# The routed FFN of the second last batch is put off by a turn like the others and stands behind the last scans

## The edit

Batch 6 is treated as batches 0 to 5 are: in turn 6 its routing and scatter stand where theirs stand, and its slot load, FFN and gather stand in turn 7, behind the scans of batch 7. The scattering of batch 7 comes ahead of the FFN of batch 6 in that turn's schedule. The output of batch 5 alone is finished beside the scans of turn 7, and the outputs of batches 6 and 7 in the last stage. Four waits are adapted.

```diff
-        LAST_LATE = NB - 3
+        LAST_LATE = NB - 2
@@ outs
-            if i < NB - 1:
+            if i < NB:
                 return (i - 2,) if i >= 2 else ()
-            return (NB - 3, NB - 2) if i == NB - 1 else (NB - 1,)
+            return (NB - 2, NB - 1)
@@ tensor engine, c_in
                                 if b + 1 < NB:
                                     pe.wait_ge(sems["clip_done"], raised("clip_done", b + 1, 4))
                                 else:
-                                    need_rows(pe, "put_done", b)
+                                    need_rows(pe, "put_done", b - 1)
@@ tensor engine, c_delta
-                        done = b if b == NB - 1 else b - 1
+                        done = b - 1
@@ tensor engine, d_slots_turn
-                    if b <= LAST_LATE:
+                    if b + 2 < NB:
                         pe.wait_ge(sems["yB_done"], raised("yB_done", b + 2, 1))
```

## What the kernel has to compute

```python
x = (8, 1024, 128) float32                       # 8 batches of 1024 tokens
x = layernorm(x + attn0(x))                      # A: angular scores against 512 keys, mixed with q_weight
x = layernorm(x + ffn0(x))                       # B: 8 experts, top 2, all computed, gated
x = layernorm(x + attn1(x))                      # C: conv, silu, 2 x 16 scans over the 1024 tokens, gate, W_out
x = layernorm(x + ffn1(x))                       # D: routed, top 1, capacity 1024 / 8 = 128

# ffn1
gates = softmax(x @ Wg); expert = argmax(gates); pos = cumsum(one_hot(expert)) - 1
keep = pos < capacity                            # a token goes to slot (expert, pos)
out = gate * (gelu(slots @ W1[e]) @ W2[e])       # fetched back from its slot
```

## Where the time went without the edit

| | |
|---|---|
| median of three runs | 1665.66 us (1662.32 to 1666.2) |
| profiled execution, its own time | 1668.04 us |
| its span, mean granted TensorE clock | 1666.3 us, 0.867 |
| TensorE (PE) busy | 77% |
| VectorE (DVE) busy | 78% |
| ScalarE (ACT) busy | 61% |
| GpSimd (POOL) busy | 47% |
| chain that ended last | PE 38%, issue 26%, DVE 24%, ACT 6%, POOL 3%, DMA 1% |

### One profiled run, no edit

How to read it: one execution, slowest core, us unless ns; L and a number is a source line. 1 busy time by engine, 2 the same in 40 slices (tenths; PEclk the granted TensorE clock), 3 DMA queues, 4 the chain that set the end, 5 groups by cost and what they waited for, 6 DMA issues and landing times.

```text
span 1666.3 us, 16085 instructions
## 1 busy us (share of the span) xinstructions
PE 1277.2 (77%) x5036; PEld 668.3 (40%) x5036; DVE 1303.2 (78%) x2428; ACT 1016.5 (61%) x1360; POOL 777.7 (47%) x476
## 2 busy tenths in 40 slices
PE   3289589858988888898888888888888886865633
PEld 1233343335325622482247423652257224641223
DVE  2533869996998799979998899979997996339821
ACT  3525766685667757686668666775767562464312
POOL 2001036823683458626663659165844573343311
PEclk9679779987999889997999799979998897877756
DMA  8000000001000100010000100010001000100001
GB/s 211 13 0 1 0 13 1 0 1 38 0 1 1 49 2 26 1 39 12 26 1 21 30 0 26 1 50 1 26 1 36 3 26 0 50 26 13 13 25 38
DMA packets 53334, 34.13 MB, mean 20 GB/s; under 512 B 7145, under 2 KB 50072, under 8 KB 53248
## 3 DMA queue, kind: packets, MB, share of 16 engines
q1 hardware_dynamic: 49152, 25.05, 5.3%
q0 software_dynamic: 4096, 8.05, 1.7%
HBM read 20.32 MB, written 13.11 MB: 20 GB/s over the span
## 4 chain that ended last, share of the span: by engine, by line
PE 38%; issue 26%; DVE 24%; ACT 6%; POOL 3%; DMA 1%; DVEq 0%; SPq 0%; POOLq 0%; ACTq 0%
PE PS L1323 7%; DVE wide L1034 5%; PE PS L1344 5%; PE PS L1468 3%; PE PS L1513 3%; PE PS L1500 3%; DVE bst L943 3%; PE PS L1391 3%; PE PS L1314 3%; DVE hidden L1104 2%; DVE wide L1163 2%; PE PS L1571 2%; PE PS L1353 2%; PE PS L1558 2%; PE PS L1519 1%
## 5 line engine op out<-in xcount | busy, mean ns | idle before, releaser
L1034 DVE TENSOR_TENSOR_SCAN wide<-wide,PS 128x1024 f32<-128x1024 f32 x256 | 583.8, 2280 | 46.6 <-PE PS L1353 39.0
L587 POOL TENSOR_TENSOR XS<-XS,wide 128x1024 f32<-128x1024 f32 x242 | 483.1, 1996 | 229.8 <-DVE clear_of L1045 222.2
L1323 PE MATMUL PS<-XT,w1b_s 128*128 128x512 f32 x512 | 311.1, 693 | 10.9 <-ACT hidden L766 10.9
L724 ACT ACTIVATE wide<-DT,nega 128x1024 f32<-128x1024 f32 x256 | 290.6, 1140 | 31.8 <-DVE wide L1034 29.2
L1344 PE MATMUL PS<-hidden,w2b_s 128*128 128x512 f32 x512 | 271.2, 612 | 10.1 <-DVE hidden L1104 9.8
L766 ACT ACTIVATE hidden<-PS,b_s 128x512 f32<-128x512 f32 x256 | 174.3, 682 | 156.7 <-DVE hidden L1104 91.3
L1104 DVE TENSOR_TENSOR hidden<-hidden,PS 128x512 f32<-128x512 f32 x256 | 168.2, 665 | 46.0 <-PE PS L1331 43.9
L1344 PEld LDWEIGHTS PS<-hidden,w2b_s 128*128 128x128 f32 x512 | 95.6, 193 | 132.6 <-issue 109.5
L1353 PE MATMUL PS<-bs3T,sel_bs 48*128 48x512 bf16 x512 | 109.8, 432 | 49.2 <-DVE wide L1034 47.3
L1323 PEld LDWEIGHTS PS<-XT,w1b_s 128*128 128x128 f32 x512 | 85.5, 203 | 88.2 <-issue 72.9
L629 POOL TENSOR_TENSOR DT<-DT,hidden 128x1024 f32<-128x1024 f32 x16 | 37.5, 2342 | 175.0 <-DVE bs L1254 155.7
(11 more groups left out here) (197 smaller groups left out, 2171.7 us busy)
## 6 DMA issues: line engine op xcount, KB each, us to landing
X<-_attn_hidden_states_dram SPq DMA_DIRECT2D x8, 512.0 KB, 4.1
XD<-slot_x SPq DMA_DIRECT2D x8, 512.0 KB, 4.9
slot_y<-Y SPq DMA_DIRECT2D x8, 512.0 KB, 3.2
out_dram<-Y SPq DMA_DIRECT2D x7, 512.0 KB, 3.5
w1d_s<-in_L_ffn_W_dram SPq DMA_DIRECT2D x1, 2048.0 KB
w2d_s<-in_L_ffn_W_dram SPq DMA_DIRECT2D x8, 256.0 KB
w1b_s<-in_L_ffn_W_dram SPq DMA_DIRECT2D x1, 1024.0 KB
w2b_s<-in_L_ffn_W_dram SPq DMA_DIRECT2D x8, 128.0 KB
```

The costliest lines, as they stand in the source:

```text
L587: g.tensor_tensor(out=YX[:, d, :], in0=YX[:, d, :], in1=HS[:, k % N_H, :], op=ALU.add)\
L724: s.activation(dA[:, k % N_A, :], DT[:, d, :], ACT.Exp, scale=nega[:, d, n_:n_ + 1])\
L1034: v.tensor_tensor_scan(HS[:, k % N_H, :], dA[:, k % N_A, :], flat(PS[:, bank:bank + 2, :]), 0.0, ALU.mult, ALU.add)\
L1323: m.matmul(PS[:, Z0 + j % 2, :], w1b_s[:, e, f * P:(f + 1) * P], XT1[:, h * CH:(h + 1) * CH], start=True, stop=True).then_inc(sems["z_ps_d ...
```

## Forecast, written ahead of the run

The prediction took one serial chain between the scans of batches 6 and 7 as the bound, with DVE the limit beside the last scans: 1665.7 - 24 - 4 + 3, about 1640 us; with gathers 1639, range 1629 to 1651.

## Timing with the edit

The edit saved 1.3% of the run time.

| | before | after |
|---|---|---|
| median | 1663.99 us (1660.78 to 1666.2, 4 runs) | 1642.02 us (1641.44 to 1642.67, 4 runs) |
| ratio, 95% interval | | 0.9874 (0.9857 to 0.9891) |
| span of the profiled execution | 1666.3 us | 1640.8 us |
| granted TensorE clock, mean | 0.867 | 0.873 |

The change is faster, by 22 us in the medians and by 25.5 us between the two profiled executions.

A forecast was written before the change was run, and what follows sets the result against it.

The forecast's parts named there:

- the hole at the end: End of turn 7: TensorE free from the positions until batch 7's slots; batch 6's FFN, about 17 us, fills it almost exactly.
- The serial stretch gives 24 us: Turn 6, ahead of batch 7's scans: 26 us goes, 13 is exposed, 11 is won by the earlier projection; about 24 us earlier.
- The 13 us for what stays exposed: Turn 6, behind batch 5's FFN: batch 6's routing 5.85 us, silu and token copy, table load; about 13 us exposed.
- The early projection: Turn 6: the projection no longer waits for routing and starts 13 us earlier, less 2 us for a turn.
- the turn that was to cost 2 us: Turn 6: one turn ahead of the FFN gives back 2 us of the projection's 13 us earlier start.
- DVE finishes one output less beside the last scans, 4 us: Beside batch 7's scans: DVE, the limit there, is spared two groups of 1.11 us and statistics; about 4 us saved.
- The last turn costs 3 us: End of turn 7: batch 6's store stands in the queue just before batch 7's slot load; 3 us charged.
- Gathers that leave GpSimd's path give 1 or 2 us more: Ahead of batch 7's first scan: gathers leaving GpSimd's path may save 1 or 2 us more.
- The way to the other side: Turns 6 and 7: exposed routing limits the gain to 10 us, batch 6's FFN delays batch 7's load 17; about 1673 us.

## Looking back

### Why the prediction was right, and where its terms were off

The main cause: the slot load and the FFN of batch 6 left the serial stretch of turn 6, in which the kernel waited for them alone, for a hole of turn 7 behind which the kernel waited anyway. The step sizes of batch 7 start 68.3 us after the output sum of batch 6 in the kernel before and 39.4 us after it in the kernel after: 28.9 us were won there, more than the 25.5 us by which the traces differ in all; the stages behind it gave a little back. With the FFN's move alone, the routing left in its old place, that distance was 45.9 us (an estimated 48 at the clock of the kernel before) and the kernel took 1644.5 us, against 1642 for the whole change; the intervals of the two overlap. With the new order of turn 6 alone it was 75.6 us and the kernel took 1670.5 us, slower than before (ratio 1.0057).

The prediction was 1639 us with a range of 1629 to 1651; 1642.0 was measured. The place of the gain and the hole at the end were foreseen rightly. That the number came so close is partly luck: the serial stretch gave 4.9 us more than its term, and the scans and the gathers about 5 to 6 us less than theirs.

- *The serial stretch gives 24 us.* Right in mechanism, too small: 28.9. The 13 us for what stays exposed (table load, silu, copy, logits, ranking) measured 14.2. The early projection was put at 13 us less 2 for a turn; the end of the FFN of batch 5 moved 17 us forward. The projection itself started 14.8 us earlier and took 7.1 us instead of 9.6, and the turn that was to cost 2 us took 0.9. The stretch ran at 1.00 of 2.4 GHz, where with the routing's gaps it had a mean of 0.80. The Trainium skill, "TensorE: Matmul & The Clock Gate", section "What's actually happening", says that the throttled state is the default and that activity releases it; the trace agrees, 0.80 with the routing's gaps and 1.00 without them.
- *DVE finishes one output less beside the last scans, 4 us.* This term failed: nothing was gained. From the first to the last of the 32 scans it is 86.43 us before and 86.71 after. The output that left did cost 3.6 us there (three scan distances above 2.43). In its place came: the scatter of batch 6, which stands on GpSimd between the two step-size adds and holds a scan back by 1.7 us; the gate of batch 6 between two scans, 0.55 us; and one DVE instruction of the remaining output that took 2.09 us instead of 0.34, 1.7 us. Moving the scatter behind the second add took the first of these away (4.14 us back to 2.40) and 1.4 us off the scans. The last stays when the scatter moves. It goes with GpSimd: the instruction started 0.10 us after an add of GpSimd (L587, 2.04 us) had started and ended 0.15 us after that add. The same shows in the earlier turns, where in each of the traces ten instructions of this line started 0.42 us into such an add of 2.00 us and took 1.72 us. In the kernel before no such instruction of turn 7 met an add. The prediction looked at what DVE lost and not at what moved in beside it.
- *The last turn costs 3 us.* Right: from the end of the scans' gate to the end of the kernel it was 87.1 us before and 90.2 after. It is about the sum of larger pieces: the slot load of batch 7 waits for the end of the FFN of batch 6 and its store, 4.8 us, and lands 0.9 us later; the output projection behind the scans takes 0.8 us more, at clock 0.60 instead of 0.71; against it the scatter took 2 us less and the FFN of batch 7 1.3 us less, at clock 0.85 instead of 0.80. That last piece was not forecast, and it is not bound to the shorter wait: with the FFN's move alone it took 20.8 us behind the same 6 us gap. With that load put ahead of the store the kernel took 1629.7 us, 12.6 us less than the change. That the FFN of 17 us fills a hole is shown by taking it out of the hole: placed ahead of the positions and the scatter, the kernel took 1648.9 us, 6.7 us more than the change by the medians and 9.8 by the traces.
- *Gathers that leave GpSimd's path give 1 or 2 us more.* They left, and nothing came of it. Before, they held the first step-size add until 1.9 us after the last write of the scan coefficients; after, the add waits for that write itself, and the matmuls ahead of it ran at clock 0.86 instead of 0.93; just before them TensorE was busy for 4.0 of 14.1 us, beside silu and routing, where it had the FFN before. From the start of the step sizes to the add it is 14.1 us before and 14.4 after.
- *The way to the other side*, 1673 us, was that routing stays exposed so that only 10 us are won in turn 6, and that the FFN doesn't fit behind the scatter; it needed both halves. Routing did stay exposed (14.2 us with silu), but the end of the FFN of batch 5 came 17 us earlier; the FFN of batch 6 did fit.

By traces the stages add up to the difference of the spans, 25.5 us: 0.2 up to the output sum of batch 6, 28.9 to the step sizes, -0.3 to the first step-size add, -0.3 to the end of the scans' gate, -3.1 to the end (0.1 is rounding).

### What to carry to other kernels

When a serial stretch holds two pieces of work, look for a later wait that the second can stand in, and price the move by both ends: the distance between two fixed instructions where it leaves, and the hole where it arrives. A reordering that looks free must be priced with what then stands behind it: here the projection ahead of the routing won 17 us up to the end of the FFN of batch 5, and alone it still made the kernel slower, because a second FFN waited for the routing. Look also at what takes the place of work that leaves: here a scatter and a gate filled what an output had freed beside the scans. On the queue of one engine, a store that waits for compute must not stand ahead of a load that is ready.

### What the runs showed of the hardware

- A transfer that is ready waits behind one that isn't, on the queue of one engine: the slot load was issued 0.46 us behind the store, and 4.8 us earlier when it was placed first. The Trainium skill, "DMA: Bandwidth & Descriptors", section "Anatomy of one DMA — SWDGE (gpsimd) path", says that a semaphore wait happens on the issuing sequencer before dispatch and not in the DMA engines. That section is about transfers that GpSimd issues; those here are SyncE's, and their traces agree with it.
- A DVE instruction that adds two operands in SBUF and starts while GpSimd runs an add ends with that add: 2.09 us instead of 0.34 beside the scans, and 1.72 us in ten places of the earlier turns of every trace, each time 0.15 us behind the add's end. The scans, whose second operand is in PSUM, took 2.29 us beside such an add as without one.
- The same FFN took 17.2 us at clock 1.00 behind a gap of 0.6 us on TensorE and 20.7 us at 0.80 behind one of 19.4 us. The length of the gap alone does not settle it: behind 6 us it took 19.4 us at 0.85 in both traces of the change, and 20.8 us at 0.79 with the FFN's move alone and with the scatter moved.
- The first indirect scatter of batch 7 was followed by 2.25 us without issue in the kernel before and in the one with the order alone, and by 0.30 us in the kernel after and in the four edits of it. Nothing here shows why.
